# One-hots of the counting stage compared in 16 bit, with an edge's place and relation kept as pairs

## The chip, the cores and the metric

One NeuronCore of a Trainium2 chip runs the whole program in one launch. The metric is the device time of a run in microseconds. The kernel before took 8066.74 us (median of 3 runs, 8062.06 to 8069.68).

## What is computed

Four layers of a graph network over 6250 nodes and 106250 edges, sorted by their target node: a relational convolution with 16 relations (two steps), an attention layer, a relational layer with 8 relations and batch norm, and two steps of mean aggregation, with residuals and norms around them. The change touches only the counts that the first layer divides by: how many edges of relation r end in node d.

```
seg = dst * N_REL + edge_type
summed = jax.ops.segment_sum(x[src], seg, num_segments=N_NODES * N_REL)
cnt = jax.ops.segment_sum(jnp.ones((src.shape[0],), x.dtype), seg, num_segments=N_NODES * N_REL)
agg = summed / jnp.maximum(cnt, 1.0)[:, None]
```

## The kernel before, in words

The edges are cut into 832 tiles of 128 (one edge per partition), 8 tiles (`G`) to a batch, 104 batches (`BATCHES`). Two tiles of SBUF hold, for each edge, one number in 32 bits: `local`, the edge's place relative to the first node of its tile or batch, and `etype`, its relation; both are 128 x 896, one column per tile. Every batch has a row in `meta` with a flag (whether the batch's eight tiles fit one window of 128 nodes) and the first node of each tile.

The counting stage runs near the start of the program, after the edge columns are transposed and before anything of the first layer. It has two workers and a ring of two buffers:

- VectorE (DVE), `relation_hot(k, b)`: L1928 compares a row 0 to 15 with the relations of the batch's 8 x 128 edges and writes `OHR` (128 x 128, bf16); L1929 compares a row 0 to 127 with their places and writes `OH` (128 x 1024, bf16), then raises `oh_ready`.
- TensorE (PE), `sum_tiles` and `sum_tile` (L1277): eight matmuls of 16 x 128, which add up how many edges of each relation fall on each place, in one of two PSUM banks by turns; it waits for `oh_ready` and raises `agg_ready`.
- DVE again, `add_tiles` with `add_window` (L1897): it loads the batch's flag and first node from `meta` into registers (L589), branches on the flag (L1906), waits until PE is through with the batch (L1909, L1910), and adds the 16 x 128 bank into `aux` at the columns of that node.

DVE's loop (L1935) takes two batches a round: for each of two, add batch k, then build the one-hots of batch k + 2. What it needs besides the arithmetic stands in its own instruction queue, one after the other: the register load, two branches, and register instructions that work out addresses and semaphore values. An instruction's address arithmetic is folded into one register instruction ahead of it: that of L1909 has two operations, those of L1897 and L1927 three, that of L589 four, that of the loop's top (L1935) five, that of L1928 two, and L1929 has a single one (`ALU_OP`), as it takes over what L1928 worked out.

After the loop PE transposes the counts (L1324), DVE takes their reciprocals (L1944 to L1950), they go out to a table, and the first layer begins. GpSimd (POOL) starts the first layer's gathers during the counting stage and then waits for the stages behind it.

Of the kernel before, what the change touches and what calls it, by code (L numbers as in the profile page):

```python
# [22 lines left out]
ALU = mybir.AluOpType  # L23
# [3 lines left out]
P = 128  # L27
NODES = 6250
EDGES = 106250
R16, R8 = 16, 8  # L30
# [9 lines left out]
G = 8  # L40
TILES = 832
BATCHES = TILES // G
ROWB = 7
# [8 lines left out]
F16 = mybir.dt.float16  # L52
# [13 lines left out]
def mid(ap, n):  # L66

    return ap.unsqueeze(1).to_broadcast([ap.shape[0], n, ap.shape[1]])


def last(ap, n):

    return ap.unsqueeze(2).to_broadcast([ap.shape[0], ap.shape[1], n])


def build(nc, a, out):
    ctx = ExitStack()
    with ctx:
        ctx.enter_context(nc.allow_non_contiguous_dma(reason="columns of indices and of biases, once"))

        def sb(name, shape, dt=FP32):
            return ctx.enter_context(nc.sbuf_tensor(name, shape, dt))

        def sem(name):
            return ctx.enter_context(nc.semaphore(name))
# [21 lines left out]
        TOUT = ROOM[:, 2 * NODES_P + 4460:2 * NODES_P + 8556].rearrange("p (b n) -> p b n", b=2)  # L107
        STG = sb("STG", [P, 2, P])
        iota_w = sb("iota_w", [P, NEAR * R16])
        iota_f = iota_w[:, 0:P]  # L110
# [6 lines left out]
        local = sb("local", [P, ROWB * P])  # L117
# [4 lines left out]
        etype = sb("etype", [P, ROWB * P])  # L122
# [33 lines left out]
        OHR = WR[:, 0:G * R16].bitcast(BF16).rearrange("p (b j r) -> p b j r", b=2, j=G)  # L156
# [19 lines left out]
        S_IN = sb("S_IN", [P, G])  # L176
        S_W = sb("S_W", [P, 3])
        COUNTS = TOUT[:, 0, 0:BLOCKS * R16]

        def oh(b, j):  # L180
            return OH[:, b, j * P:(j + 1) * P]

        def oh16(b):

            return OH[:, b, 0:G * P // 2].bitcast(BF16).rearrange("p (j d) -> p j d", j=G)
# [91 lines left out]
        def blocks_of(g):  # L277

            return range(4 * g, min(4 * g + 4, XBLOCKS))

        def columns_of(g):

            return slice(4 * g * P, (blocks_of(g)[-1] + 1) * P)
# [20 lines left out]
        iota_h = sb("iota_h", [P, KEYS], F16)  # L304
# [80 lines left out]
        turn_sb = sem("turn_sb")  # L385
# [201 lines left out]
        def meta_of(engine, k, at, n, most=NODES - 1):  # L587

            _, values = nc.values_load_multi_w_load_instructions(meta[0:1, bass.ds(k, 1), at:at + n].rearrange("o k m -> o (k m)"),  # L589
                                                                 engines=[engine.engine], min_val=0, max_val=most,  # L590
                                                                 skip_runtime_bounds_check_because="VectorE clamps what meta holds")
            return values

        def tile_first(engine, k, j):

            _, values = nc.values_load_multi_w_load_instructions(
                meta[:, :, :].rearrange("o k m -> o (k m)")[0:1, bass.ds(k * META + (j + 4), 1)],
                engines=[engine.engine], min_val=0, max_val=NODES - 1)
            return values[0]

        def dense_first(engine, d, kk, j):

            _, values = nc.values_load_multi_w_load_instructions(
                meta[:, :, :].rearrange("o k m -> o (k m)")[0:1, bass.ds((d * CYCLE + kk) * META + (j + (4 + G)), 1)],
                engines=[engine.engine], min_val=0, max_val=NODES - 1)
            return values[0]
# [19 lines left out]
        def _(sp):  # L626
# [38 lines left out]
            sp.wait_ge(degree, 3)  # L665
            sp.dma_start(one_over.rearrange("(k p) r -> p k r", p=P), COUNTS.rearrange("p (k r) -> p k r", r=R16)).then_inc(over_out, 16)
            sp.wait_ge(over_out, 16)
# [1121 lines left out]
        def _(dve):  # L1789
# [132 lines left out]
            dve.wait_ge(turn_a, 1)  # L1922
            dve.wait_ge(turn_sb, 2)

            def relation_hot(k, b):

                dve.wait_ge(count.agg_ready, k * G + G)  # L1927
                dve.tensor_tensor(OHR[:, b, :, :], mid(iota_f[:, 0:R16], G), last(etype[:, bass.ds(k * G, G)], R16), ALU.is_equal)  # L1928
                dve.tensor_tensor(oh16(b), mid(iota_f[:, :], G), last(local[:, bass.ds(k * G, G)], P),  # L1929
                                  ALU.is_equal).then_inc(count.oh_ready, 1)  # L1930

            for b in range(2):
                relation_hot(b, b)
            dve.wait_ge(counted, 1)
            with dve.Fori(0, BATCHES // 2 - 1) as i:  # L1935
                for b in range(2):
                    add_tiles(count, 2 * i + b, b)
                    relation_hot(2 * i + b + 2, b)
# [4 lines left out]
            counts = PS[:, 4:6, :].rearrange("p a n -> p (a n)")[:, 0:BLOCKS * R16]  # L1943
            dve.tensor_scalar(COUNTS, counts, 1.0, None, ALU.max).then_inc(degree, 1)  # L1944
            dve.tensor_reduce(inv_degree[:, :], counts.rearrange("p (k r) -> p k r", r=R16), AXIS.X, ALU.add).then_inc(degree, 1)
            dve.wait_ge(degree, 2)
            dve.reciprocal(COUNTS, COUNTS).then_inc(degree, 1)
            dve.tensor_scalar(inv_degree[:, :], inv_degree[:, :], 1.0, None, ALU.max).then_inc(degree, 1)
# [200 lines left out]
            for g in range(GROUPS):  # L2149
# [5 lines left out]
                n = min(2, m)  # L2155
# [221 lines left out]
            for t in STEPS:  # L2377
                g = t
                if 0 <= g < GROUPS:
                    m, b = len(blocks_of(g)), g % 2  # L2380
# [36 lines left out]
                if 0 <= g < GROUPS:  # L2417
# [3 lines left out]
                    rows = X[:, columns_of(g)].rearrange("p (n f) -> p n f", f=P)  # L2421
# [290 lines left out]
            for g in range(GROUPS + LAG):  # L2712
# [4 lines left out]
                if g >= LAG:  # L2717
# [3 lines left out]
                    rows = X[:, columns_of(g - LAG)].rearrange("p (n f) -> p n f", f=P)  # L2721
# [33 lines left out]
```

## Time and profile before

| | |
|---|---|
| median of 3 runs | 8066.74 us |
| profiled execution, its own time | 8070.37 us |
| its span | 8068.5 us |
| counting stage, first one-hot to last add | 43.1 to 227.9 us |

The profile's page gives for the whole span a busy share of 59% for PE, 33% for DVE, 21% for ACT and 51% for POOL; its slices show DVE at its busiest at the very beginning. Where a row says DVEq or PEldq it is an instruction of that engine's queue (a register, load or branch instruction), not work of the engine's data path; these are not counted as busy. All times are from the start of the span.

### The profile page before, as it was taken

Reading aid. Unit: us, or ns where it says so; the run is one execution under the profiler, and the core shown is the slowest. Engines: PE = TensorE matmul, PEld = TensorE weight load, DVE = VectorE, ACT = ScalarE, POOL = GpSimd, SP = SyncE. Lnnn points to the kernel's source line nnn. Section 1 sums busy time; section 2 is a strip of 40 time slices with the busy share of each in tenths; the row PEclk is TensorE's granted clock in tenths of the full one; section 3 lists DMA queues with packets and bytes.
Section 4 is the critical chain, followed back from the end, with each engine's and each line's share of the span. In section 5 each row is a group of like instructions: output and inputs, shape, how many; then the busy total and the mean of one; then the engine's idle time right before and its main releaser. Section 6 shows DMA issues by size and latency. Waiting matters only on the chain. (4 is left out here: it accounts for less than half of the span.)

```text
span 8068.5 us, 110361 instructions
## 1 busy us (share of the span) xinstructions
PE 4791.3 (59%) x25432; PEld 3981.2 (49%) x25433; DVE 2680.0 (33%) x10126; ACT 1726.0 (21%) x5020; POOL 4105.0 (51%) x4271
## 2 busy tenths in 40 slices
PE   5666666666666667344444446455555546776676
PEld 3566666656666666333333335344444434444444
DVE  8322222222222222344444436233333352223222
ACT  0111111111111112322222324223232240001001
POOL 2355555545555554344444453555555546554555
PEclk6777888887788888555656557677767677777777
DMA  2444444431111111222222222122212223333332
GB/s 62 97 109 110 109 109 110 107 93 38 37 38 37 39 39 33 57 57 56 57 57 58 56 56 54 55 72 62 70 61 63 70 85 103 111 104 110 109 109 90
DMA packets 383069, 594.88 MB, mean 74 GB/s; under 512 B 120484, under 2 KB 289989, under 8 KB 372421
## 3 DMA queue, kind: packets, MB, share of 16 engines
q1 hardware_dynamic: 245156, 310.79, 13.7%
q0 software_dynamic: 133120, 276.30, 13.2%
q14 instruction: 592, 4.84, 0.2%
q10 hardware_dynamic: 4128, 1.75, 0.1%
q8 instruction: 73, 1.20, 0.1%
HBM read 519.07 MB, written 69.42 MB: 73 GB/s over the span
## 5 line engine op out<-in xcount | busy, mean ns | idle before, releaser
L1418 PE MATMUL PS<-ROOM 128*128 128x128 f32 x8320 | 1524.5, 363 | 753.1 <-ACT ROOM L1019 656.7
L1418 PEld LDWEIGHTS PS<-ROOM 128*128 128x128 f32 x8320 | 1464.2, 275 | 828.9 <-ACT ROOM L1019 516.1
L846 POOL DMA_INDIRECT GB<-table,IDX x832 | 813.8, 978 | 776.2 <-ACT IDX L993 544.3
L1019 ACT COPY ROOM<-PS 128x512 f32<-128x512 f32 x1040 | 571.5, 594 | 1060.7 <-remote 665.9
L2083 DVE TENSOR_TENSOR ROOM<-ROOM,PS 128x128 f32 x312 | 90.2, 289 | 2012.2 <-remote 1180.7
L846 POOL DMA_INDIRECT GB<-in_x,IDX x416 | 401.9, 966 | 516.4 <-ACT IDX L993 395.7
L806 POOL DMA_INDIRECT GB<-table_gat,IDX x416 | 394.1, 947 | 433.6 <-DVE ROOM L2245 321.1
L846 POOL DMA_INDIRECT ROOM<-table,IDX x416 | 413.4, 994 | 359.9 <-ACT IDX L993 236.6
L806 POOL DMA_INDIRECT H<-table_gat,IDX x416 | 397.6, 956 | 367.6 <-DVE ROOM L2245 241.1
L846 POOL DMA_INDIRECT H<-in_x,IDX x416 | 405.5, 975 | 347.2 <-ACT IDX L993 223.8
L818 POOL DMA_INDIRECT GB<-table,IDX x416 | 396.6, 953 | 345.5 <-ACT IDX L926 168.1
L846 POOL DMA_INDIRECT H<-table,IDX x416 | 397.5, 956 | 282.6 <-ACT IDX L993 154.3
L818 POOL DMA_INDIRECT ROOM<-table,IDX x416 | 395.9, 952 | 255.0 <-issue 135.7
L1552 PE MATMUL PS<-V,hsel 64*8 64x16 f32 x208 | 21.6, 182 | 693.5 <-DVE V L2261 671.0
L1432 PE MATMUL PS<-OH,GB 128*128 128x256 f32 (+1 forms) x1664 | 365.0, 375 | 101.1 <-issue 61.5
L1569 PE MATMUL PS<-ROOM,OH 128*128 128x144 f32 x1664 | 420.9, 444 | 1.1 <-DVE ROOM L2245 1.1
L1569 PEld LDWEIGHTS PS<-ROOM,OH 128*128 128x128 f32 x1664 | 390.5, 326 | 2.7 <-issue 1.2
L1432 PEld LDWEIGHTS PS<-OH,GB 128*128 128x128 f32 x1664 | 311.3, 234 | 139.2 <-issue 85.1
L1552 PEld LDWEIGHTS PS<-V,hsel 64*8 64x8 f32 x208 | 12.3, 85 | 715.5 <-issue 715.5
L987 ACT CAST ROOM<-PS 128x550 f32 x390 | 259.4, 665 | 415.8 <-remote 192.3
L1974 DVE TENSOR_TENSOR ROOM<-ROOM,SPARE 128x50 bf16 x390 | 149.7, 384 | 566.9 <-ACT SPARE L988 435.3
L1645 PE MATMUL PS<-ROOM,PACK 128*128 128x384 bf16 x1274 | 302.1, 404 | 0.0
(415 smaller groups left out, 8318.2 us busy)
## 6 DMA issues: line engine op xcount, KB each, us to landing
H<-one_over SPq DMA_DIRECT2D x416, 128.0 KB
ROOM<-one_over SPq DMA_DIRECT2D x416, 128.0 KB
neighbours<-ROOM SPq DMA_DIRECT2D x26, 1700.0 KB
ROOM<-neighbours SPq DMA_DIRECT2D x26, 1700.0 KB
PACK<-neighbours SPq DMA_DIRECT2D x26, 1700.0 KB
ROOM<-local_row SPq DMA_DIRECT2D x104, 256.0 KB
GB<-table,IDX POOLq DMA_INDIRECT x1248
ROOM<-table,IDX POOLq DMA_INDIRECT x832
```

The source lines that it names most:

```text
L806: pool.indirect_dma_start(out=out[:, j, :], out_offset=None, in_=r.table.dram[:, :], in_offset=bass.IndirectOffsetOnAxis(ap=idx[:, j:j + 1 ...
L818: pool.indirect_dma_start(out=RING_ROWS[c][:, j * P:(j + 1) * P], out_offset=None, in_=m.table.dram[:, :], in_offset=bass.IndirectOffsetOn ...
L846: pool.indirect_dma_start(out=r.rows[c][:, j * P:(j + 1) * P], out_offset=None, in_=r.dram[:, :], in_offset=bass.IndirectOffsetOnAxis(ap=I ...
L987: act.copy(MADE_HALVES[:, :, :, bass.ds(offsets[n] + 1, SPAN - 1)], counted_of(2)[:, :, :, 1:SPAN])
L1019: act.copy(to.rearrange("p r (j d) -> p r j d", j=r.per), of.rearrange("p (j d r) -> p r j d", j=r.per, d=NEAR))\
L1418: ins = nc.tensor.matmul(PS[:, 4, 0:P], r.near[1 - b][:, t * P:(t + 1) * P], r.weights[:, t * P:(t + 1) * P], start=t == 0, stop=t == r.re ...
L1432: ins = nc.tensor.matmul(PS[:, n, j % r.per * r.cols:(j % r.per + 1) * r.cols], r.rows[c][:, j * P:(j + 1) * P], r.hot[b][:, j * r.cols:(j ...
L1552: nc.tensor.matmul(PS[0:HEADS, 4, 0:SLOTS], hsel64[:, :], V[:, :, :].rearrange("p j a -> p (j a)"), start=True, stop=True).then_inc(chain_ ...
L1569: ins = nc.tensor.matmul(PS[:, 1 - b, 0:MW_COLS], hot(1 - b)[:, j, :], MW[:, 1 - b, j, :], start=j == 0, stop=j == G - 1)
L1645: ins = nc.tensor.matmul(PS[:, bank, 0:3 * P], NEIGH[e][:, h, 0:P], XS[:, h, :], start=h == 0, stop=h == XBLOCKS - 1)
L1974: dve.tensor_tensor(column, column, SIDE[:, n, :].unsqueeze(2), ALU.add).then_inc(mx_cor, 1)
L2083: dve.tensor_tensor(dst, dst, PS[:, 5, 0:P], ALU.add).then_inc(added, 1)
```

## The change

`iota_h` is the row 0, 1, 2, ... in 16-bit floats that the kernel has for a later stage. Two new tiles in 16 bit, `ETYPE_2` and `LOCAL_2`, hold every edge's relation and place twice, side by side, capped at 2048; they lie in `TOUT`, a part of the big tile `ROOM` that is free at that time. Two DVE instructions on 128 x 1792 columns fill them once, ahead of the first one-hot, and the first one-hot waits for both (`turn_sb` 5). The two compares then read 16-bit operands throughout: the row in pairs of neighbours, and the edge's number as a pair that is read again for every pair of columns, so that the innermost step of every operand is one. Sizes, outputs, matmuls, adds and loop stay as they were.

```
+        LOCAL_2, ETYPE_2 = [TOUT[:, 1, n * ROWB * P:(n + 1) * ROWB * P].bitcast(F16).rearrange("p (k t) -> p k t", t=2) for n in range(2)]
...
+            dve.tensor_scalar(ETYPE_2, last(etype[:, :], 2), 2048.0, None, ALU.min).then_inc(turn_sb, 1)
+            dve.tensor_scalar(LOCAL_2, last(local[:, :], 2), 2048.0, None, ALU.min).then_inc(turn_sb, 1)
+            dve.wait_ge(turn_sb, 5)
+
+            def in_pairs(of, k, columns):
+
+                return of[:, bass.ds(k * G, G), :].unsqueeze(2).to_broadcast([P, G, columns // 2, 2])
+
+            def pairs(rows):
+
+                return rows.rearrange("p j (d t) -> p j d t", t=2)
+
             def relation_hot(k, b):
 
                 dve.wait_ge(count.agg_ready, k * G + G)
-                dve.tensor_tensor(OHR[:, b, :, :], mid(iota_f[:, 0:R16], G), last(etype[:, bass.ds(k * G, G)], R16), ALU.is_equal)
-                dve.tensor_tensor(oh16(b), mid(iota_f[:, :], G), last(local[:, bass.ds(k * G, G)], P),
+                dve.tensor_tensor(pairs(OHR[:, b, :, :]), pairs(mid(iota_h[:, 0:R16], G)), in_pairs(ETYPE_2, k, R16), ALU.is_equal)
+                dve.tensor_tensor(pairs(oh16(b)), pairs(mid(iota_h[:, 0:P], G)), in_pairs(LOCAL_2, k, P),
                                   ALU.is_equal).then_inc(count.oh_ready, 1)
```

DVE's queue around the first one-hot, before (the lines of the change are one to thirteen higher than those of before):

```order
L1891 TENSOR_SCALAR SPARE<-hsel,vecs 128x8 x3
L1928 TENSOR_TENSOR ROOM<-iota_w,etype 128x128
L1929 TENSOR_TENSOR OH<-iota_w,local 128x1024
L1928 TENSOR_TENSOR ROOM<-iota_w,etype 128x128
L1929 TENSOR_TENSOR OH<-iota_w,local 128x1024
```

and in the change (L1926 and L1927 fill the pairs, L1941 and L1942 are the two compares):

```order
L1892 TENSOR_SCALAR SPARE<-hsel,vecs 128x8 x3
L1926 TENSOR_SCALAR ROOM<-etype 128x1792
L1927 TENSOR_SCALAR ROOM<-local 128x1792
L1941 TENSOR_TENSOR ROOM<-iota_h,ROOM 128x128
L1942 TENSOR_TENSOR OH<-iota_h,ROOM 128x1024
```

Two wide instructions stand ahead of the first compare; nothing else moves.

DVE's queue in the loop, from the address of a one-hot over the loop's end to the next add's branch, before (ISA is a folded register instruction, REGISTER_ALU a single one):

```order
L1927 ISA
L1928 ISA [waits count_agg_ready]
L1928 TENSOR_TENSOR ROOM<-iota_w,etype 128x128
L1929 REGISTER_ALU
L1929 TENSOR_TENSOR OH<-iota_w,local 128x1024
L1935 REGISTER_ALU
L1935 COMPARE_AND_BRANCH
L589 TENSOR_LOAD meta
L1906 COMPARE_AND_BRANCH
```

and in the change:

```order
L1940 ISA
L1941 ISA [waits count_agg_ready]
L1941 TENSOR_TENSOR ROOM<-iota_h,ROOM 128x128
L1942 ISA
L1942 TENSOR_TENSOR OH<-iota_h,ROOM 128x1024
L1948 REGISTER_ALU
L1948 COMPARE_AND_BRANCH
L590 TENSOR_LOAD meta
L1907 COMPARE_AND_BRANCH
```

The order is the same. The register instruction ahead of the place compare was a single addition and is a folded one now, because the new tiles are 16-bit views inside `ROOM` with an offset of their own: three operations (add, times 2, add). The one ahead of the relation compare has four operations where it had two.

## Rows read from the trace of the kernel before

**Rows 1.** Stretches: busy time of each engine in 100 us of the counting stage.
```profile
100.00:200.00 100.00, 58.94 (x464) 42.98 (x464) 94.80 (x174) 0.00 (x0) 6.38 (x5) 0.50 0.01 3
```

**Rows 2.** Groups of instructions by line, 50 to 225 us (busy us, mean ns, idle before).
```profile
L1929 DVE TENSOR_TENSOR OH<-iota_w,local 128x1024 bf16<-128x1024 f32 x101 | 123.1, 1219 | 0.0
...
L1928 DVE TENSOR_TENSOR ROOM<-iota_w,etype 128x128 bf16<-128x128 f32 x101 | 29.6, 293 | 7.3
L1897 DVE TENSOR_TENSOR ROOM<-ROOM,PS 16x128 f32 x101 | 27.5, 272 | 2.5 <-issue 0.7
```

**Rows 3.** Timeline, DVE and PE, one round of the loop (start, length).
```profile
119.23 0.29 DVE L1928 TENSOR_TENSOR ROOM<-iota_w,etype 128x128 bf16<-128x128 f32 x1
...
119.44 1.22 DVE L1929 TENSOR_TENSOR OH<-iota_w,local 128x1024 bf16<-128x1024 f32 x1
120.58 0.27 DVE L1897 TENSOR_TENSOR ROOM<-ROOM,PS 16x128 f32 x1
...
120.79 1.02 PE L1277 MATMUL PS<-OH,ROOM 128*16 128x128 bf16 x8 [0.86 <-DVE OH L1929]
120.82 0.29 DVE L1928 TENSOR_TENSOR ROOM<-iota_w,etype 128x128 bf16<-128x128 f32 x1
121.03 1.22 DVE L1929 TENSOR_TENSOR OH<-iota_w,local 128x1024 bf16<-128x1024 f32 x1
122.28 0.27 DVE L1897 TENSOR_TENSOR ROOM<-ROOM,PS 16x128 f32 x1
...
122.70 0.29 DVE L1928 TENSOR_TENSOR ROOM<-iota_w,etype 128x128 bf16<-128x128 f32 x1
```

**Rows 4.** Lines' own instructions, DVE's queue, 119.3 to 120.7 us (duration ns, start).
```profile
L589 DVEq FUSED_REGOPS  x1: 75/75/75, 119.4 to 119.4; - x1
...
L1906 DVEq COMPARE_BRANCH  x1: 47/47/47, 120.4 to 120.4; - x1
...
L1927 DVEq FUSED_REGOPS  x1: 57/57/57, 120.6 to 120.6; - x1
```

**Rows 5.** The same, DVE's queue, 121.2 to 122.7 us, in order of time.
```profile
L1935 DVEq FUSED_REGOPS  x1: 85/85/85, 121.2 to 121.2; - x1
...
L589 DVEq TENSOR_LOAD <-meta x1: 528/528/528, 121.3 to 121.3; - x1
...
L1909 DVEq FUSED_REGOPS  x1: 53/53/53, 122.0 to 122.0; - x1
...
L1910 DVEq ALU_OP  x1: 40/40/40, 122.1 to 122.1; - x1
...
L1897 DVEq FUSED_REGOPS  x1: 64/64/64, 122.2 to 122.2; - x1
...
L1927 DVEq FUSED_REGOPS  x1: 64/64/64, 122.5 to 122.5; - x1
...
L1928 DVEq FUSED_REGOPS  x1: 53/53/53, 122.6 to 122.6; - x1
```

**Rows 6.** The register load behind the loop, and DVE's timeline there.
```profile
L589 DVEq TENSOR_LOAD <-meta x1: 530/530/530, 226.6 to 226.6; - x1
...
226.29 0.27 DVE L1897 TENSOR_TENSOR ROOM<-ROOM,PS 16x128 f32 x1
227.67 0.28 DVE L1897 TENSOR_TENSOR ROOM<-ROOM,PS 16x128 f32 x1 [1.11 <-PE PS L1277]
```

**Rows 7.** Timelines of DVE and of PE at the stage's start.
```profile
43.14 0.28 DVE L1928 TENSOR_TENSOR ROOM<-iota_w,etype 128x128 bf16<-128x128 f32 x1
...
48.34 0.28 DVE L1897 TENSOR_TENSOR ROOM<-ROOM,PS 16x128 f32 x1 [2.45 <-PE PS L1277]
...
47.46 0.61 PE L1277 MATMUL PS<-OH,ROOM 128*16 128x128 bf16 x8 [3.34 <-issue]
```

**Rows 8.** Lines of other stages, for bounds (ns min/median/max, starts).
```profile
L1873 DVE TENSOR_SCALAR ROOM<-ROOM x1: 628/628/628, 26.4 to 26.4; 128x896 f32<-128x896 f32 x1
...
L1876 DVE TENSOR_SCALAR GB<-iota_w x1: 1086/1086/1086, 27.2 to 27.2; 128x896 f32<-128x896 f32 x1
...
L2186 DVE TENSOR_SCALAR ROOM<-ROOM,pidx x104: 467/468/607, 3327.5 to 4916.2; 128x1024 bf16<-128x1024 bf16 x104
...
L1974 DVE TENSOR_TENSOR ROOM<-ROOM,SPARE x390: 372/382/449, 5073.6 to 6589.9; 128x50 bf16 x195
```

## The prediction

> **What bounds the kernel now.** I began with the page's forty slices, which show one place where DVE is the busiest engine: the first two hundred microseconds, the counting stage, the only stage that the change touches. Everything behind it waits for the counts, so what the stage gains or loses goes into the total one to one. The view of stretches says there that DVE is busy 94.8 of 100 us, PE 58.9, and ACT, POOL and the DMA engines next to nothing [rows 1]. The groups by line divide DVE's time: the place compare 1219 ns a batch, the relation compare 293, the add 272 [rows 2]. Read so far, this is a stage bound by DVE's arithmetic, and its largest instruction is the one the change makes cheaper.
>
> The timeline of one round says otherwise. A round of two batches lasts from one relation compare to the next but one, 119.23 to 122.70 us: 3.47 us [rows 3]; 51 such rounds make 177 of the stage's 185 us. In the second half of the round the place compare begins at 121.03 and ends at 122.25, the add begins at 122.28 and ends at 122.55, and the next relation compare begins only at 122.70 [rows 3]. DVE's data path waits 0.15 us there, and no view names a releaser for it. PE is no candidate: the matmuls whose sums this add takes run from 120.79 to 121.81 [rows 3], and the queue's waiting instruction (L1910) passes at 122.1 [rows 5].
>
> What fills the time is DVE's queue. In order: the loop's register instruction at 121.2 (85 ns), the load of flag and node from 121.3 (528 ns), the branch, then register instructions at 122.0, 122.1 and 122.2; the add begins when the last is through. Behind the add come a branch and register instructions at 122.5 and 122.6, and the relation compare begins when that one is through [rows 3, 5]. These instructions and the steps between them follow one another without a hole from one relation compare to the next.
>
> The first half decides it. There the place compare runs until 120.66 and the add cannot begin before 120.58 [rows 3], so the data path does bind the add. But the queue does not stand still for it: its branch behind the add starts at 120.4, before the add itself, and the next one-hot's registers are worked out at 120.6 [rows 4], so that the relation compare starts at 120.82, about as long after the queue handed over the add as in the other half. The delay of the add is not handed on. So the 3.47 us are the queue's own, and the compares lie beside it.
>
> Nor is the load slow because DVE is busy. Behind the loop one takes 530 ns from 226.6 on, while DVE has nothing to do between 226.56 and 227.67 [rows 6]; inside the loop it takes 528 [rows 5]. A shorter compare doesn't shorten it.
>
> **The change, part by part.**
>
> The place compare. Its time is 161 ns plus 1.03 ns a column, from 293 ns at 128 and 1219 at 1024 columns [rows 2]. No row shows two 16-bit sources with an inner step of one. The lower bound is the one-source 16-bit instruction on 1024 columns, 468 ns [rows 8], the upper no gain, 1219. I take two columns per step, 161 + 512 x 1.03 = 690 ns, which lies nearer the 16-bit row; likewise 227 ns for the relation compare. Together 0.6 us of DVE a batch are saved, and I cost that at nothing, since the cover is the queue, which takes its 1.74 us a batch in either case. Were the cover gone, it would be worth 102 x 0.6 = 61 us.
>
> The Trainium skill speaks for another sum. Its page "Perfetto Trace Analysis", section Identifying the Most-Contended Engine, takes the engine of highest occupancy in a regime for the bottleneck; that is DVE here, and the sum would be the 61 us. The rows of one round disagree, and the measurement decides: occupancy counts the compares that the queue hides.
>
> The queue. The change keeps every queue instruction and makes two of them longer. By the rows a folded register instruction takes 53 ns with two operations (L1909), 57 to 64 with three (L1927, L1897), 75 with four (L589), 85 with five (L1935), and a single one 40 (L1910) [rows 4, 5]. The relation compare's goes from two operations to four, 53 to 75: 22 ns more. The place compare's goes from a single one to three, 40 to between 57 and 64: 17 to 24 more. That is 39 to 46 ns a batch; I take 43. The queue is what paces the loop, so all of it shows: 102 x 0.043 = 4.4 us. The ends are nothing (if a folded one costs as much as a single one) and 102 x (32 + 45) ns = 7.9 us (if both cost as much as the longest row).
>
> The two fills. They stand ahead of the first compare, at 43.14 [rows 7], on 1792 columns. The bounds are the two one-source 32-bit rows on 896 columns: 628 and 1086 ns [rows 8], which at twice the columns give 1.1 and 2.0 us. With the lower, the compares of the first batch start at about 45.4 and are through by 46.8 even at the old speed. PE starts its first matmul at 47.46 after 3.34 us in which nothing held it that the trace shows but its own queue [rows 7], so the fills vanish in that gap; the first add waits for PE and comes at 48.34 as before. With the upper bound the first batch is ready at about 48.1 to 48.7, and 0.8 to 1.4 us show. I take the lower, since row and fill both go from SBUF to SBUF with one 32-bit source, and keep 1.4 us for the range.
>
> The end. The last matmuls may start up to 0.5 us earlier, since they wait for the last place compare; but the load and registers ahead of the last add [rows 6] are the queue's again. I take nothing and leave 0.5 us for the range.
>
> The sum: 8070.37 + 4.4 = 8074.8 us against the profiled execution. That execution is 3.6 us above the median of the runs, so against the median it is 8066.74 + 4.4 = 8071 us. A measurement of this kernel can tell about 0.2%, 16 us, from no change.
>
> **The rivals.**
>
> *DVE's data path paces the loop after all.* For it: 94.8% busy, and in the first half the add does wait for the compare. Against it: the add's delay goes no further, and 0.15 us of the second half are idle. It would give 8067 - 61, about 8006 us; PE's 1.02 us of matmuls a batch would still fit in the 1.14 us left. I give it 5%.
>
> *The 16-bit form brings no speed*: the compare still takes 1.2 us, because the repeated pair isn't read two at a time. The Trainium skill's "VectorE: DVE Perf Modes", section The perf-mode tier table, gives two-source instructions twice the rate with 16-bit operands in SBUF, an estimate of 0.69 us here; no run yet shows it. Without that speed the time would be the same 8071 us, since the compare is covered at its old length. 12%.
>
> *The pattern in pairs is slow*, and the time goes up. The nearest row for a 16-bit compare or add on awkward steps is L1974: 382 ns for 50 columns [rows 8], which is (382 - 161) / 50 = 4.4 ns for each jump. If every pair cost that, the place compare would take 161 + 512 x 4.4 = 2.4 us, 1.2 more than now. The queue hides some 0.15 us of it a batch (1.74 less the 1.59 us from one place compare over the add to the next in the first half of the round [rows 3]), so it decides from about 1.4 us on, and would cost 102 x 1.05 = 107 us: 8174. Against it: there the jumps are 136 columns apart and written, here a pair is read again and the writes are dense. 3%.
>
> **How the numbers follow.** 80% for the forecast with fast compares, 12% for the same time without them, 5% for a data path that paces, 3% for slow pairs. Both first cases stay within 0.2%: same 0.92, faster 0.05, slower 0.03. The range takes the unknown costs, -0.5 to +9.3 us, and the spread of the runs before (8062 to 8070): 8062 to 8079, which leaves out the last two cases.
>
> **What would show it.** Right: place compares of about 0.7 us, DVE's busy share in 100 to 200 us down to about 60, a round of 3.55 instead of 3.47 us, an idle DVE ahead of every add, register instructions of 75 and about 60 ns ahead of the compares, and a first matmul still near 47.5. Wrong: a round well under 3.4 us would mean that the queue waits for the data path somewhere that I took for its own pace; a load that gets shorter, or adds that start when the compares end, would say where. A round over 3.7 us with compares above 1.4 us would be the slow pairs.

## The result and the profile after

The changed kernel takes 8108.29 us (median of 11 runs, 8080.32 to 8126.52) where the kernel before takes 8071.10 beside it (11 runs, 8045.61 to 8083.66): ratio 1.005, 95% interval 1.0035 to 1.0065. It is slower by 0.5%, outside the range, and on the side to which 3% were given. Its profiled execution takes 8100.55 us, with a span of 8098.7, which is 30.2 us over the span before.

First comes the same stretch of the counting stage as in [rows 1]:

```profile
100.00:200.00 100.00, 57.82 (x456) 42.12 (x456) 62.47 (x171) 0.00 (x0) 0.00 (x0) 0.50 0.00 0
```

DVE's busy time fell from 94.8 to 62.5 us, and PE did a little less work in the 100 us, not more. One clean round, DVE's timeline (start, length), beside [rows 3]:

```profile
120.18 0.23 DVE L1941 TENSOR_TENSOR ROOM<-iota_h,ROOM 128x128 bf16<-128x128 f16 x1 [0.16 <-issue]
120.33 0.69 DVE L1942 TENSOR_TENSOR OH<-iota_h,ROOM 128x1024 bf16<-128x1024 f16 x1
121.38 0.28 DVE L1898 TENSOR_TENSOR ROOM<-ROOM,PS 16x128 f32 x1 [0.36 <-issue]
...
123.28 0.28 DVE L1898 TENSOR_TENSOR ROOM<-ROOM,PS 16x128 f32 x1 [0.64 <-issue]
123.72 0.23 DVE L1941 TENSOR_TENSOR ROOM<-iota_h,ROOM 128x128 bf16<-128x128 f16 x1 [0.16 <-issue]
```

A round lasts 120.18 to 123.72, 3.54 us where it was 3.47, and DVE now idles 0.36 and 0.64 us ahead of the adds. The lines' own instructions in DVE's queue (duration ns min/median/max, first and last start), beside [rows 5]; one view for each of three lines:

```profile
L1941 DVEq FUSED_REGOPS  x57: 75/75/75, 100.5 to 199.5; - x57
```
```profile
L1942 DVEq FUSED_REGOPS  x57: 57/57/57, 100.6 to 199.6; - x57
```
```profile
L590 DVEq TENSOR_LOAD <-meta x56: 523/526/530, 101.1 to 198.2; - x56
```

The two register instructions are 75 and 57 ns, and the load is as long as before. The stage's start, DVE's timeline, beside [rows 7]:

```profile
43.27 1.08 DVE L1926 TENSOR_SCALAR ROOM<-etype 128x1792 f16<-128x1792 f32 x1
44.27 1.08 DVE L1927 TENSOR_SCALAR ROOM<-local 128x1792 f16<-128x1792 f32 x1
45.38 0.22 DVE L1941 TENSOR_TENSOR ROOM<-iota_h,ROOM 128x128 bf16<-128x128 f16 x1
...
48.46 0.28 DVE L1898 TENSOR_TENSOR ROOM<-ROOM,PS 16x128 f32 x1 [1.51 <-PE PS L1278]
```

The fills are 1.08 us each and vanish: the first add comes at 48.46 instead of 48.34. All of this is as forecast, and together it is worth some 4 us. Another 31 us lie in a stretch of which no forecast was made. The groups of DVE's instructions in the whole stage (50 to 225 us), beside [rows 2], show it in the last columns:

```profile
L1942 DVE TENSOR_TENSOR OH<-iota_h,ROOM 128x1024 bf16<-128x1024 f16 x81 | 55.5, 685 | 0.0
L1898 DVE TENSOR_TENSOR ROOM<-ROOM,PS 16x128 f32 x81 | 22.3, 276 | 73.1 <-issue 38.4 <-remote 31.0 <-PE PS L1278 3.7
```

In the same 175 us there are 81 adds instead of 101, and DVE sat idle for 31.0 us ahead of adds with "remote" as the cause: a semaphore was raised just then, and no instruction of the core that had just ended explains it. The timeline says where, and who else was at work (all engines but PE's weight loads, a piece of the stretch):

```profile
61.47 1.01 PE L1278 MATMUL PS<-OH,ROOM 128*16 128x128 bf16 x8 [0.89 <-DVE OH L1942]
...
64.34 0.69 DVE L1942 TENSOR_TENSOR OH<-iota_h,ROOM 128x1024 bf16<-128x1024 f16 x1
64.96 0.95 POOL L847 DMA_INDIRECT GB<-in_x,IDX  x1 [0.30 <-issue]
65.15 1.01 PE L1278 MATMUL PS<-OH,ROOM 128*16 128x128 bf16 x8 [2.67 <-DVE OH L1942]
66.22 0.94 POOL L847 DMA_INDIRECT GB<-in_x,IDX  x1 [0.30 <-issue]
67.46 0.95 POOL L847 DMA_INDIRECT GB<-in_x,IDX  x1 [0.30 <-issue]
68.72 0.95 POOL L847 DMA_INDIRECT GB<-in_x,IDX  x1 [0.30 <-issue]
69.97 0.94 POOL L847 DMA_INDIRECT GB<-in_x,IDX  x1 [0.30 <-issue]
70.92 0.28 DVE L1898 TENSOR_TENSOR ROOM<-ROOM,PS 16x128 f32 x1 [5.90 <-remote]
...
71.50 0.68 DVE L1942 TENSOR_TENSOR OH<-iota_h,ROOM 128x1024 bf16<-128x1024 f16 x1
72.31 1.01 PE L1278 MATMUL PS<-OH,ROOM 128*16 128x128 bf16 x8 [6.14 <-DVE OH L1942]
```

PE starts the eight matmuls of a batch 0.12 us after its one-hots are done (64.34 + 0.69 = 65.03, then 65.15), and by the trace they end at 66.16. DVE adds the batches in order. The add at 70.92 takes the matmuls of 61.47, which had ended at 62.48, 8.4 us earlier; in [rows 3] that step takes 0.47 us (121.81 to 122.28). The add of the matmuls of 65.15 is the one after that:

```profile
89.33 0.28 DVE L1898 TENSOR_TENSOR ROOM<-ROOM,PS 16x128 f32 x1 [17.14 <-remote]
...
92.96 0.95 POOL L847 DMA_INDIRECT H<-in_x,IDX  x1 [0.30 <-issue]
98.53 0.28 DVE L1898 TENSOR_TENSOR ROOM<-ROOM,PS 16x128 f32 x1 [7.94 <-remote]
```

It starts at 89.33, 23.2 us after their end, and the add at 98.53 takes the matmuls of 72.31, 25.2 us after theirs. The adds wait for PE's report, the semaphore `agg_ready` (L1910), and for DVE's own add before (L1911), which was long done. The queue ahead of the add of 70.92 parts this wait from the rest; the second of these two instructions holds the wait for `agg_ready`:

```profile
L1910 DVEq FUSED_REGOPS  x1: 53/53/53, 65.4 to 65.4; - x1
```
```profile
L1911 DVEq ALU_OP  x1: 40/40/40, 70.7 to 70.7; - x1
```

The register load had taken its usual 526 ns from 64.7 on, and none that began between 50 and 100 us took more than 537. So it is the report that comes late. Four gaps between adds (3.69, 7.16, 18.41 and 9.20 us from 60.1, 63.8, 70.9 and 89.3 on) exceed half a round each, by 31 us in all. They lie inside the time in which POOL runs the first layer's first 32 gathers, 52.4 to 93.9 us, and reach a few microseconds past it. Apart from the first gap of the stage, every round before 60 and behind 99 us is clean. The last add starts at 262.2 us instead of 227.7, 34.5 later, and the run is longer by about as much: 30 us in the profiled executions, 37 by the medians.

The gathers were there before, too, but at another pace. The kernel before, all engines' timeline, of which DVE's place compares and POOL's gathers are shown:

```profile
58.52 1.22 DVE L1929 TENSOR_TENSOR OH<-iota_w,local 128x1024 bf16<-128x1024 f32 x1
59.27 1.28 POOL L846 DMA_INDIRECT GB<-in_x,IDX  x1 [0.30 <-issue]
...
60.40 1.22 DVE L1929 TENSOR_TENSOR OH<-iota_w,local 128x1024 bf16<-128x1024 f32 x1
60.86 1.58 POOL L846 DMA_INDIRECT GB<-in_x,IDX  x1 [0.30 <-issue]
```

59.27 + 1.28 is 60.55, 0.81 us after the place compare ended (59.74); 60.86 + 1.58 is 62.44, 0.82 us after the next one ended (61.62). So it goes for 31 of the 32: a gather that meets a place compare at its beginning ends 0.82 us after that compare. Two gathers fit into a round, 1.73 us apart on average, and the last ends at 107.6. With the short compare a gather mostly meets none, takes 0.95 us, and they follow one another every 1.25 us. Part of this pace is the stall's own doing: up to the first late report, at about 60 us, the gathers started 1.25 to 1.64 us apart, and once DVE stands still there is hardly a compare left to meet.

The Trainium skill has a rule that fits this hold: "SBUF — State Buffer", section Who interferes with whom, says that a DVE instruction with two inputs in SBUF contends with a GpSimd instruction that reads SBUF (the gather reads its row numbers from `IDX`), and that the order of issue decides which of the two blocks. The trace agrees where the compare comes first: it is waited out whole, and the gather's remaining 0.82 us follow. Where the gather comes first the trace shows no hold: the place compare of 60.40 began inside the gather of 59.27 and took its 1.22 us, as all 32 place compares did that began inside a gather of the kernel before; there the measurement decides.

### The profile page after: what moved, and what is told of

Same layout as the page of the kernel before. It is cut to its first block and busy times, and to the rows that moved or that the text cites. A ratio compares the mean times of both kernels' runs of the same rounds, so it can differ in the third digit from the quotient of the medians.

```text
span 8098.7 us, 110363 instructions
## 1 busy us (share of the span) xinstructions
PE 4810.7 (59%) x25432; PEld 3995.6 (49%) x25433; DVE 2623.8 (32%) x10128; ACT 1728.3 (21%) x5020; POOL 4093.1 (51%) x4271
```

## The experiments

The theory: POOL's gathers, once they follow one another every 1.25 us, make PE's reports to DVE late, and the long place compare of the kernel before kept them slower than that by accident. The rivals: the 16-bit form itself disturbs PE; DVE's idle time as such; the transfers rather than POOL; any busy POOL. Below, "lost in gaps" is what the gaps between adds exceed half a round by, taken from the trace as above, where it is over 0.2 us; the small one at the stage's start (0.9 us in the kernel before) is counted in. "Last add" is its start.

| kernel | round, us | lost in gaps | last add | ratio to before (95%) |
|---|---|---|---|---|
| before | 3.47 | 0.9 | 227.7 | |
| the change | 3.54 | 32.2 | 262.2 | 1.005 (1.0035 to 1.0065) |
| change, gathers held | 3.54 | 1.0 | 230.8 | 1.0023 (1.0009 to 1.0037) |
| before, gathers held | 3.47 | 1.4 | 227.6 | 1.0016 (0.9999 to 1.0032) |
| before, 32-bit compare of half the tiles | 3.47 | 34.0 | 260.6 | 1.002 (1.0003 to 1.0038) |
| change, DVE filled | 3.92 | 32.8 | 282.7 | 1.0042 (1.0017 to 1.0066) |
| before, compare split in two | 3.71 | 32.5 | 271.4 | 1.0044 (1.0028 to 1.0061) |
| change, half the gathers | 3.54 | 14.0 | 243.5 | single run |
| change, plain transfers instead | 3.54 | 0.8 | 230.7 | single run |
| change, memsets instead | 3.54 | 0.6 | 230.9 | single run |
| change, gathers paced | 3.54 | 1.0 | 230.6 | 1.0004 (0.9991 to 1.0017) |
| paced, one word per batch | 3.07 | 0.4 | 207.1 | 0.9949 (0.9936 to 0.9963) |
| before, one word per batch | 3.23 | 1.2 | 216.3 | 0.9972 (0.9958 to 0.9986) |

Runs of one kernel scatter by up to 0.8% (27 runs of the kernel before took 8030.58 to 8095.55 us), so the trace's columns carry more than the ratios do.

**The gathers held until the counts are done**, in the change and in the kernel before:

```diff
+            pool.wait_ge(count_ps, 1)
             gather_near(near_a)
```

> The change, with POOL's first gathers held until PE has the counts, so that none run during counting. If the gathers are what holds back PE's reports to DVE between 60 and 98 us, no round is longer than 3.6 us, the counting stage lasts 188 to 191 us instead of 219, and the run is within 0.15% of the kernel before. If the stall comes from the 16-bit compares whatever else runs, rounds of 5 to 20 us stay, and the run is 0.3% or more slower. If the first layer misses its early gathers, the rounds are clean but up to 20 us come back behind the counting stage.

> The kernel before, with the same gathers held until PE has the counts: a control for what holding them costs. Both theories: rounds of 3.47 us as before, and a time within 0.15% of the kernel before; if it is 10 to 20 us slower, the hold has a price of its own, to be taken off the run above.

In the change the gaps are gone: 1.0 us, last add at 230.8, 3.1 us behind the kernel before, which is what the longer round costs (51 x 0.066 = 3.4). The adds (groups by line, 50 to 225 us) wait for nothing "remote" any more:

```profile
L1899 DVE TENSOR_TENSOR ROOM<-ROOM,PS 16x128 f32 x99 | 27.3, 276 | 51.0 <-issue 49.6 <-PE PS L1279 1.4
```

So the gathers are needed for the loss. In the kernel before the hold changes nothing in the stage. It has a price of its own: the first one-hot of the first layer comes 42.1 us (kernel before) or 43.1 us (change) after the last add instead of 29.4, so it is no cure, and the change with the hold is not within the expected 0.15% of the kernel before.

**The 32-bit compare of half the tiles**, so that it is short without the 16-bit form. Half the edges are not counted.

```diff
+            for b in range(2):
+                dve.memset(oh16(b)[:, G // 2:G, :], 0.0)
...
-                dve.tensor_tensor(oh16(b), mid(iota_f[:, :], G), last(local[:, bass.ds(k * G, G)], P),
+                dve.tensor_tensor(oh16(b)[:, 0:G // 2, :], mid(iota_f[:, :], G // 2), last(local[:, bass.ds(k * G, G // 2)], P),
```

> The kernel before in 32 bit, but the place compare makes only four of the eight tiles (the other four stay zero, so half of the edges are not counted): about 0.69 us at the old rate, DVE as idle as in the change, no 16-bit mode. If the stall comes from DVE's idle time (POOL's gathers running unhindered at 0.95 us each), rounds of 5 to 20 us show up between 55 and 100 us and the run is 20 to 50 us slower. If it comes from the 16-bit mode, the rounds are 3.47 us throughout and the run is within 0.1% of the kernel before.

The compare takes 684 ns, the same as the 16-bit one, the gathers run from 52.2 to 92.8 us, and 34.0 us are lost. The adds, 50 to 225 us:

```profile
L1897 DVE TENSOR_TENSOR ROOM<-ROOM,PS 16x128 f32 x82 | 22.7, 276 | 69.2 <-issue 35.1 <-remote 32.1 <-PE PS L1277 2.0
```

The 16-bit form is out as a condition; a short compare is enough. The round also stays at 3.47 us with half the compare's time gone, and that is the queue as the pace, without any change to its instructions.

**DVE filled again**, with two 32-bit compares of 256 columns into scratch ahead of each 16-bit one:

```diff
+                for to in (PLACED[b], MADE[b]):
+                    dve.tensor_tensor(to[:, :].bitcast(BF16).rearrange("p (j d) -> p j d", j=2), mid(iota_f[:, :], 2), mid(iota_f[:, :], 2),
+                                      ALU.is_equal)
```

> The change with two 32-bit compares of 256 columns into scratch ahead of each place compare, so that DVE is about as busy as before. If DVE's idle time is the cause, POOL's gathers go back to 1.3 to 1.6 us, the rounds are 3.55 to 3.8 us and the stall is gone. If the 16-bit mode is the cause, the long rounds stay.

The round went to 3.92 us, and still 32.8 us were lost while the gathers ran. By the expectation this would point to the 16-bit mode, which the run before rules out; neither of its branches thought of the length of an instruction. DVE's idle time as such is not it: filling it with short instructions (two of 418 ns) does not hold POOL.

**The kernel before with its place compare cut in two**, the same 32-bit work:

```diff
+                for h in range(2):
+                    ins = dve.tensor_tensor(oh16(b)[:, h * (G // 2):(h + 1) * (G // 2), :], mid(iota_f[:, :], G // 2),
+                                            last(local[:, bass.ds(k * G + h * (G // 2), G // 2)], P), ALU.is_equal)
+                ins.then_inc(count.oh_ready, 1)
```

> The kernel before with the place compare written as two 32-bit instructions of 512 columns (about 690 ns each by 161 + 512 x 1.03) instead of one of 1024: the same work, a little longer in all. Theory A (the length of one DVE instruction is what held POOL's gathers back): the gathers run freely at about 1 us each, one per 1.25 us, and the stall of some 30 us appears; 8095 to 8105 us in the profiled execution. Theory B (the total of 32-bit two-source compare time in a round holds POOL back, however it is cut): gathers stay at two per round, mean 1.4 us, no gap over 2.6 us. In both the round is up to 0.3 us longer, since two compares of 0.69 us, the relation compare and the add make 1.95 us where the queue takes 1.74, so up to 15 us more from that alone.

Theory A held, and this is the plainest of the runs: no 16-bit operand, no change in the work, and the kernel before loses 32.5 us (its profiled execution, 8086.92 us, is under the 8095 to 8105 expected). Its timeline, all engines:

```profile
58.96 1.29 DVE L1930 TENSOR_TENSOR OH<-iota_w,local 128x512 bf16<-128x512 f32 x2
59.04 1.42 POOL L846 DMA_INDIRECT GB<-in_x,IDX  x1 [0.31 <-issue]
60.38 1.02 PE L1277 MATMUL PS<-OH,ROOM 128*16 128x128 bf16 x8 [0.71 <-issue]
60.76 0.94 POOL L846 DMA_INDIRECT GB<-in_x,IDX  x1 [0.30 <-issue]
61.82 0.28 DVE L1897 TENSOR_TENSOR ROOM<-ROOM,PS 16x128 f32 x1 [1.58 <-PE PS L1277]
```

The gather of 59.04 ends at 60.46. A half is 685 ns, so the first one ended at about 59.65 and the gather 0.81 us later, although the second half was still running until 60.25: it slipped in between the two. What holds a gather is one instruction's length.

**Half of the gathers.** The change, with the second 16 gathers held until the counts are done (`pool.wait_ge(count_ps, 1)` ahead of the third batch's):

> The change with the second 16 of the 32 early gathers held until the counts are done; the first 16 run as before. Theory (PE's reports come late while POOL's gathers follow one another unhindered, and catch up when they end): 16 gathers at 1.25 us end at about 72 us; the loss grows with the length of the burst, so the long gaps between adds lie between 56 and 76 us, none later, and sum to 8 to 16 us instead of 32; rounds clean (3.54 us) from 78 us on. Rival (the first gathers set something off that runs its course by itself): gaps up to 98 us and a loss near 32. Rival (only the gathers of the tiles in the region H, the second 16, hurt): no gap at all, loss under 2 us.

16 gathers ran from 53.1 to 73.6 us, 14.0 us were lost, and the last long gap ended at 76.3. The loss goes with the burst's length, and it ends shortly after it. The groups by line, 50 to 225 us:

```profile
L1905 DVE TENSOR_TENSOR ROOM<-ROOM,PS 16x128 f32 x92 | 25.4, 276 | 60.6 <-issue 45.8 <-remote 14.2 <-PE PS L1285 0.6
```

**Plain transfers, and memsets, in place of the gathers** (which are held as above):

```diff
+            for n in range(4 * G):
+                sp.wait_ge(count.oh_ready, 6 + 2 * n // 3)
+                sp.dma_start(ROWS16[n // G][:, n % G * P:(n % G + 1) * P], a["x"][n * P:(n + 1) * P, :]).then_inc(plain_in, 16)
```
```diff
+            for n in range(40):
+                if n > 3:
+                    pool.wait_ge(set_once, n - 3)
+                pool.memset(ROWS16[n % 4], 0.0).then_inc(set_once, 1)
```

> The change with POOL's gathers held until the counts are done, and 32 plain transfers of the same size (128 rows of 512 bytes, same tiles, other rows of x) issued by SP in their place, about one per 1.2 us (three for every two batches). The gathers then overwrite what they brought, so only the transfers' load is there, not POOL's work. If the transfers themselves (DMA engines, their semaphore increments) make PE's reports late: gaps between adds of 3 us and more between 60 and 110 us, loss over 5 us. If it is POOL's work in issuing gathers: no gap over 2.5 us, loss under 2 us, round 3.54 us. I expect the second.

> The change with the gathers held until the counts are done and 40 memsets of 128 x 1024 in the same tiles on POOL in their place, one after the other (about 0.9 us each), so POOL is as busy and no DMA is issued. Theory (it is the issuing of gathers that makes PE's reports late): no gap over 2.6 us, excess under 2 us. Rival (any POOL work that follows without a pause does it): gaps of 3 us and more between 53 and 90 us, loss over 5 us.

Neither loses anything in the stage. The transfers of the first (its view of DMA issues, 50 to 112 us) and POOL's memsets of the second (groups by line, the same stretch):

```profile
GB<-in_x SPq DMA_DIRECT2D x16, 64.0 KB, 1.8
H<-in_x SPq DMA_DIRECT2D x16, 64.0 KB, 1.9
```
```profile
L858 POOL MEMSET GB<- 128x1024 f32 x20 | 18.4, 947 | 7.7 <-DMA pen_row<-GB 7.7
L858 POOL MEMSET H<- 128x1024 f32 x20 | 18.4, 947 | 0.0
```

32 transfers of 64 KB at about the gathers' pace do no harm, and neither does a POOL that works without a pause on instructions of the gathers' length (947 ns). It takes gathers issued by POOL. The plain rows lie in sequence in memory and the gathered ones don't, so the kind of transfer is not fully parted from who issues it.

**The gathers paced by hand**, one a batch:

```diff
+                            if hold and isinstance(k, int):
+                                hold(k * G + j)
...
-            gather_near(near_a)
+            gather_near(near_a, hold=lambda n: pool.wait_ge(count.oh_ready, 6 + n))
```

> The change with the 32 early gathers paced by hand: gather n waits until DVE has made the one-hots of batch n + 5, so one gather a batch (1.77 us) where the change lets one go every 1.25 us; the kernel before had two per 3.47 us round by accident. Theory (the pace of POOL's gathers makes PE's reports late): no gap over 2.6 us between adds, round 3.54 us, last add at about 231 us, near stage started as early as before (first one-hot of layer 1 at about 264 us), total 4 us over the kernel before plus or minus its scatter: ratio 1.0005 (0.9985 to 1.002), against 1.005 for the change. Rival (any gather beside the shorter compares delays the reports, however paced): gaps of 3 us and more, ratio 1.003 and over.

No gap, last add at 230.6, and the first one-hot of the first layer at 259.4 us (257.1 before): 28.8 us after the last add, so unlike the hold the pacing costs nothing behind. The adds, 50 to 225 us:

```profile
L1905 DVE TENSOR_TENSOR ROOM<-ROOM,PS 16x128 f32 x99 | 27.3, 276 | 51.1 <-issue 51.1
```

The total is within 0.2% of the kernel before. With its loss removed, the change can't be told from what the prediction said of it.

**One word per batch**, on the paced change and on the kernel before: DVE makes `flag * (base + 1)` of all batches once, and the loop loads that one value.

```diff
-                flag, base = meta_k or meta_of(dve, k, 0, 2)
+                if r.kind == "count":
+                    flag = one_word(k)
+                    base = nc.s_assert_within(flag - 1, 0, NODES - 1, ...
...
+            dve.scalar_tensor_tensor(ONE_WORD, meta[:, 0:BATCHES, 1], 1.0, meta[:, 0:BATCHES, 0], ALU.add, ALU.mult).then_inc(turn_sb, 1)
```

> The paced change with flag and node of a batch in one word (made once on DVE ahead of the loop), so DVE's queue loads one value a batch instead of two (about 303 ns instead of 525). If the queue is what paces the loop once the compares are short: round 3.54 less 2 x 0.22 = 3.10 us, plus perhaps 0.04 for a longer register instruction; 51 rounds save 20 to 22 us, last add at about 210 us, and the total is 18 us under the kernel before: ratio 0.998 (0.996 to 0.9995). The risk: with a round of 3.10 us the gathers go one per 1.55 us, nearer to the 1.25 at which the reports come late; then gaps over 2.5 us appear and the gain is lost. If the queue is not the pace: round stays at 3.5 us.

> The kernel before with the same single word. Its compares of 1219 and 293 ns and the add of 272 make 1.78 us a batch, so DVE's data path takes over: round 3.4 to 3.5 us, at most 4 us saved, ratio 0.9995 (0.998 to 1.001). If its round falls under 3.3 us, the data path was not next in line and my account of the loop is wrong.

The load in DVE's queue of the first (110 to 200 us), and its round:

```profile
L1915 DVEq TENSOR_LOAD <-ROOM x59: 300/306/315, 110.2 to 199.4; - x59
```
```profile
140.43 0.23 DVE L1960 TENSOR_TENSOR ROOM<-iota_h,ROOM 128x128 bf16<-128x128 f16 x1 [0.16 <-issue]
...
143.50 0.22 DVE L1960 TENSOR_TENSOR ROOM<-iota_h,ROOM 128x128 bf16<-128x128 f16 x1 [0.16 <-issue]
```

The load fell from 526 to 306 ns, and the round from 3.54 to 3.07 us, by twice 0.23: a queue that paces hands on what is taken from it. This kernel is the fastest of all, 8024.85 us beside 8058.25, 33 us or 0.5% under the kernel before, and more than the 0.05 to 0.4% expected. The stage explains 21 of these (207.1 against 227.7); the interval puts the gain at about 30 us or more, so the rest is hardly scatter. It lies in stages that the edit doesn't touch, and its cause was not followed. In the kernel before the word is worth more than I expected: its round fell to 3.23 us, not 3.4 to 3.5, and under the 3.3 at which I had called my account of the loop wrong. What was wrong is the term of the data path: I had added the lengths of compares and add (1.78 us a batch), but they overlap at their ends. The prediction's own 1.59 us from one compare over the add to the next gives 3.18, near what was measured. So with a shorter queue DVE's arithmetic is next in line, and there the short compares do pay: 3.23 to 3.07, 9 us of the stage.

**Gathers spaced in the first two layers, too**, by a small memset between any two of a batch:

```diff
+                            if r is not near_c and j < G - 1:
+                                pool.memset(batch_first[:, :], 0.0).then_inc(spaced, 1)
+                                pool.wait_ge(spaced, (k + r.first) * (G - 1) + (j + 1))
+                                pool.sem_inc(near_passed, 1)
```

> The paced kernel with one word, and a small memset (128 x 128, about 0.2 us, waited for) on POOL between any two of the eight gathers of a batch, in the counting stage and in the first two layers, so that gathers follow one another every 1.5 us or more instead of 1.25. Theory (wherever gathers follow one another at 1.25 us, PE's reports come late and somebody waits for them): ACT and DVE wait less after PE's work in the first two layers, and these layers get shorter by some 10 to 100 us; ratio to the kernel before 0.985 to 0.994, against 0.995 without the memsets. Rival (bursts of eight gathers are too short for that, or the layers wait for other things): the layers keep their length within 10 us, ratio 0.995. Rival (the gathers are on the path of these layers): 8 x 0.3 us a batch more, up to 2.4 x 208 = 500 us longer, ratio up to 1.06.

8242.59 us beside 7968.94 for the kernel before in the same runs, ratio 1.0348 (1.0328 to 1.0368): slower, by the third of the expectations. The memset and its wait spaced the gathers more than meant (median 1.98 us from one to the next, where it is 1.25). That fits gathers that are on the path of these layers; whether reports are late there was not settled.

## Why the prediction was wrong

**What held.** The compares (685 and 225 ns; 690 and 227 forecast) and with them the two-columns-a-step reading against its rival of no speed; the Trainium skill's "VectorE: DVE Perf Modes", section The perf-mode tier table, agrees, with an estimate of 0.69 us by its rate beside 0.685 measured. The register instructions (75 and 57 ns), the load, the fills, the round (3.55 forecast, 3.54 measured), DVE's busy share near 60, and the queue as the pace: the compare of half the tiles left the round alone, and the shorter load moved it by its own length. The 4.4 us of longer register instructions were 3.1 to 3.4.

**The step that failed** is "0.6 us of DVE a batch are saved, and I cost that at nothing, since the cover is the queue". The queue does cover the time, but the long compare did something else besides: it held POOL's gathers to two a round. Shorter, it let them run, PE's reports came late, and the gaps between adds cost 31 us where I had put nothing. I named what hides the saved time and never asked whom the shorter instruction sets free. The rows for it were in the trace of before: gathers of 1.28 and 1.58 us by turns beside DVE's compares, where the same line takes 0.95 later on (L846, median 947 ns). I read POOL as "next to nothing" in 100 to 200 us [rows 1], a stretch that begins when nearly all of the gathers are done.

**The sentence "PE is no candidate"** holds for the round at 120 us from which it was read, and for no round between 60 and 99 us of the changed kernel, where the report came up to 25 us after the matmuls' end. One clean round was taken for 51.

**The rivals.** None was this one. The slower side was given to slow pairs, which did not occur; the right rival (a wait on PE's reports that takes the place of the covered compare) was not among them. The data path as the pace (5%) is out in this kernel: the compares became shorter and the round longer.

**What stays open.** Whether PE itself is held up or only its report is late: the matmuls' ends in a trace are modelled. Against a held PE speaks that it started the matmuls of 65.15 and 72.31 while the reports of the batches ahead of them were still out, until 70.7 and 89.1 us. Three more things can be said. The reports of DVE to PE in the same microseconds are prompt (0.12 us from one-hot to matmul). Late reports gather while the burst lasts, and end some 3 to 5 us after it. And they go with the spacing: every kernel whose gathers followed one another every 1.25 us had them; with 1.57 us on average (paced, one word; 1.39 to 1.69 by turns) and more there were none. That the spacing itself decides is not shown. In every kernel without the loss that ran the gathers during the count, they were also tied to the round, by the long compare or by the wait on `oh_ready`, and no run spaced them freely. Nor was tried where between 1.25 and 1.57 us the late reports begin.

## What to carry to other kernels

A long instruction can be another engine's brake. Before you make one shorter and cost it at nothing because something hides its time, list who runs beside it in every stretch of the stage, not only in a clean round, and look whose durations depend on it: two lengths by turns, locked to the round, are the mark. When a queue paces a loop, take from the queue first; only then does faster arithmetic show, and here both together, with the gathers paced, made the kernel 0.5% faster than before.

## What the runs showed of the hardware

- A gather of POOL (128 rows of 512 bytes) takes 0.95 us alone. If a DVE compare of two SBUF inputs runs when it begins, it ends 0.82 us after that compare (31 of 32 gathers of the kernel before): 1.28 and 1.58 us beside 1.22 us compares. A compare that begins inside a gather keeps its 1.22 us. Two compares of 0.69 us with nothing between them let it through after the first.
- While such gathers follow one another every 1.25 us, DVE learns of the end of PE's matmuls late, by up to 25 us, and 32 gathers cost 32 us of a stage in which the two work hand in hand; 16 cost 14. Gathers 1.57 us apart on average and tied to the round, plain transfers of the same size from SP, or memsets of 0.95 us on POOL cost nothing.
- A register load in DVE's queue takes 306 ns for one value and 526 for two; the one of two takes 530 ns with DVE idle, too.
